# A decoder with a sparse expert stage: the first main slot made ready by tile 14, the second slot's rows from two loads, and the last two outputs in two buffers

### What is the reference?

```python
x = x + attn(layernorm(x), w_qkv, w_proj)        # 16 heads of 32, rope, softmax over the tile
x = x + wkv(w, u, layernorm(x), ctx_2048)        # k = layernorm(x), v = ctx: a recurrence along the tokens
x = x + ffn(layernorm(x), Wg, W1, W2, W3)

# ffn: 8 experts, each token goes to its best 2
scores = einsum('btd,ed->bte', x, Wg)
topk_s, topk_i = top_k(scores, 2)
probs = softmax(topk_s)
for e in range(8):                               # hidden width 352
    h = silu(x @ W1[e].T) * (x @ W2[e].T)
    y += w[..., e:e+1] * (h @ W3[e].T)
```

### What was edited?

- Expert 0's count is raised a second time, to 512, once tile 14 is counted. The fourth slot of expert 0, the first main slot, is thus complete with tile 14's entries; its rows are loaded by `main_rows`, and `first_gather` waits for fifteen tiles instead of sixteen.
- The second main slot is either expert 0's next or expert 1's first. The first rows of both are loaded (`tokens`, `other_row`), and `second_id` chooses by expert 0's number of main slots.
- The outputs of the last two slots are scaled into two buffers (`x3n` with `ids_end`, and `o_sb` with `ids_out`); the transfers still follow one another.
- The order of the work from tile 12 on is rewritten on PE, ACT, DVE, POOL and SP, and the first layer norm's statistics of some groups move to other steps.

```diff
             def first_gather():
-                pool.wait_ge(s["x3_out"], 16 * B)
+                pool.wait_ge(s["x3_out"], 16 * (B - 1))
                 pool.wait_ge(s["m_idg"], 1)
-                pool.wait_ge(s["m_xT"], 1)
+                pool.wait_ge(s["m_xT"], 3)
                 gather()
...
-            def scatter(j):
+            def scatter(j, rows=o_sb, ids=ids_out, end=False):
 
                 wait_prev(pool, s["held_y"], j - EARLY)
                 pool.wait_ge(s["m_yok"], j + 1)
+                if end:
+                    pool.wait_ge(s["m_sc"], 16 * j)
                 carry(1, s["held_y"])
...
             enter(15)
             scatter_early(1)
-            first_gather()
-            scatter_early(2)
             second_gather()
             third_gather()
+            scatter_early(2)
...
+            def main_rows():
+                sp.wait_ge(s["entry_out"], 32 * (B - 1))
+                sp.wait_ge(s["zero_ok"], 1)
+                sp.dma_start(tokens[:, 0:1, :], slot_rows[:, EARLY:EARLY + 1, :]).then_inc(s["first_in"], 16)
+
             def slot_rows_in(e):
 
                 if e == 0:
                     sp.wait_ge(s["entry_out"], 32 * B)
-                    sp.wait_ge(s["zero_ok"], 1)
-                    a = 0
+                    sp.dma_start(tokens[:, 1:B - EARLY, :], slot_rows[:, EARLY + 1:B, :]).then_inc(s["tokens_in"], 16)
+                    sp.dma_start(other_row[:], slot_rows[:, B:B + 1, :]).then_inc(s["tokens_in"], 16)
...
             x3_to_rows(15)
+            main_rows()
             load_second(0)
             slot_rows_in(0)
+            slot_rows_in(1)
             load_second(1)
-            for e in range(1, E):
+            for e in range(2, E):
                 slot_rows_in(e)
...
@@ PE, the end of the order @@
+            early_turn_h(2)
             rank(6)
-            early_turn_h(2)
+            main_x()
             totals()
+            main_gate_up()
             early_down(2)
-            main_x()
-            main_gate_up()
             pe.wait_ge(s["tab_set"], 1)
             slots(pe, moe)
...
@@ DVE @@
-            def fill_up():
-
-                dve.wait_ge(s["cnt_ps"], 1)
-                v.tensor_tensor(short[:], at["full"], att[:, 2, 48:48 + E], ALU.subtract).then_inc(s["short_ok"], 1)
-                dve.wait_ge(s["short_ok"], 1)
+            def fill_up(r, goal):
+
+                dve.wait_ge(s["cnt_ps"], r + 1)
+                v.tensor_tensor(short[:], at[goal], att[:, 2, 48:48 + E], ALU.subtract).then_inc(s["short_ok"], 1)
+                dve.wait_ge(s["short_ok"], 2 * r + 1)
...
             def second_id():
+
                 dve.wait_ge(s["tokens_in"], 32)
-                v.tensor_copy(idg[:, 1:2], tokens[:, 1, 0:1]).then_inc(s["m_idg"], 1)
+                then(v.tensor_tensor(choice[:, 0:1], other_row[:, 0, 0:1], tokens[:, 1, 0:1], ALU.subtract))
+                then(v.scalar_tensor_tensor(out=choice[:, 1:2], in0=cnt[:, 0:1], scalar=1.5, in1=choice[:, 0:1], op0=ALU.is_lt, op1=ALU.mult))
+                v.tensor_tensor(idg[:, 1:2], tokens[:, 1, 0:1], choice[:, 1:2], ALU.add).then_inc(s["m_idg"], 1)
...
                 if M2:
+                    rows, ids = o_sb, ids_out
                     dve.wait_ge(s["m_y"], k - 1)
-                    wait_prev(dve, s["m_sc"], 16 * (k - 2))
-                    v.tensor_scalar(ids_out[:], tokens[:, bass.ds(k - (EARLY + 2), 1), 0], 0.0, None, ALU.add)
-                    v.tensor_scalar(o_sb[:], att[:, 0, :], tokens[:, bass.ds(k - (EARLY + 2), 1), 1], None, ALU.mult).then_inc(s["m_yok"], 1)
+                    if X:
+                        wait_prev(dve, s["m_sc"], 16 * (k - 2))
+                    elif M1:
+                        rows, ids = x3n, ids_end
+                        dve.wait_ge(s["m_xT"], EARLY + 2)
+                    else:
+                        dve.wait_ge(s["m_sc"], 16 * (k - 3))
+                    v.tensor_scalar(ids[:], tokens[:, bass.ds(k - (EARLY + 2), 1), 0], 0.0, None, ALU.add)
+                    v.tensor_scalar(rows[:], att[:, 0, :], tokens[:, bass.ds(k - (EARLY + 2), 1), 1], None, ALU.mult).then_inc(s["m_yok"], 1)
...
@@ DVE, the end of the order @@
             add_x2(15)
             stats_3(15)
-            place_group(5)
+            fill_up(1, "fuller")
             norm_3(15)
-            rest_of(dve, 0, 0)
-            rest_of(dve, 0, 1)
+            early_h(2)
+            rest_of(dve, 0, 3)
+            first_id()
             take_scores(15)
             choose(15)
             pick_group(6)
             count(6)
-            early_h(2)
             weigh_group(6)
             place_group(6)
+            rest_of(dve, 0, 0)
+            rest_of(dve, 0, 1)
+            low_x(EARLY)
             slots_per_expert()
+            second_id()
             slot_table()
-            first_id()
+            third_id()
+            main_h()
             rest_of(dve, 1, 0)
-            low_x(EARLY)
-            second_id()
             rest_of(dve, 1, 1)
-            third_id()
             rest_of(dve, 1, 2)
             rest_of(dve, 1, 3)
-            main_h()
```

More of the change, by code:

```diff
@@ L34 @@
 CONSTS = [("ident", P), ("cosq", HD), ("sinq", HD), ("cos", HD), ("sin", HD), ("iota", NS), ("tri", P), ("ones", P), ("thr", 128),
-          ("base", 8), ("full", 8), ("entry", 64)]
+          ("base", 8), ("full", 8), ("fuller", 8), ("entry", 64)]
 def wait_prev(eng, sem, n):
@@ L103, in decoder @@
         begins = sb("begins", [P, E], I32)
+        other_row = sb("other_row", [P, 1, 2])
+        choice = sb("choice", [P, 2])
         nslot = sb("nslot", [P, 1], I32)
@@ L109, in decoder @@
         ids_out = sb("ids_out", [P, 1], U32)
+        ids_end = sb("ids_end", [P, 1], U32)
         holdp = sb("holdp", [P, 3])
@@ L287, in enter @@
                     pool.wait_ge(s["table_in"], 16)
-                if e == 11:
-                    pool.wait_ge(s["first_in"], 16)
+                if e == 11 or e == B - 1:
+                    pool.wait_ge(s["first_in"], 16 if e == 11 else 32)
                 pool.wait_ge(s["dest_ok"], g + 1)
@@ L362, in carry @@
                 nc.gpsimd.tensor_tensor(holdp[:, c:c + 1], holdp[:, 2:3], holdp[:, 2:3], ALU.add).then_inc(sem, 1)
-            def scatter(j):
+            def scatter(j, rows=o_sb, ids=ids_out, end=False):
                 wait_prev(pool, s["held_y"], j - EARLY)
                 pool.wait_ge(s["m_yok"], j + 1)
+                if end:
+                    pool.wait_ge(s["m_sc"], 16 * j)
                 carry(1, s["held_y"])
-                nc.gpsimd.indirect_dma_start(out, bass.IndirectOffsetOnAxis(ap=ids_out[:], axis=0), o_sb[:], None,
+                nc.gpsimd.indirect_dma_start(out, bass.IndirectOffsetOnAxis(ap=ids[:], axis=0), rows[:], None,
                                              compute_op=ALU.add).then_inc(s["m_sc"], 16)
@@ L380, in moe @@
                 if M2 and not (isinstance(k, int) and k < EARLY + 3):
-                    scatter(k - 3)
+                    if M1 or X:
+                        scatter(k - 3)
+                    else:
+                        scatter(k - 3, x3n, ids_end, True)
                 if M2:
@@ L384, in _ @@
             enter(9)
-            y_rows(12)
             split_o(14)
             enter(10)
+            y_rows(12)
             add_ctx(13)
             gather_early(0)
-            y_rows(13)
+            gather_early(1)
             add_ctx(14)
-            gather_early(1)
             split_o(15)
             gather_early(2)
-            enter(11)
+            y_rows(13)
             y_rows(14)
             add_ctx(15)
+            enter(11)
             enter(12)
-            y_rows(15)
-            scatter_early(0)
             enter(13)
             enter(14)
+            y_rows(15)
+            first_gather()
+            scatter_early(0)
             enter(15)
             scatter_early(1)
-            first_gather()
-            scatter_early(2)
             second_gather()
             third_gather()
+            scatter_early(2)
             pool.wait_ge(s["x2_out"], 16 * 11)
@@ L414, in _ @@
             n = pool.value_load(nslot[0:1, 0:1], min_val=E - 3, max_val=NS - 4) + (EARLY + 3)
-            scatter(n - 1)
+            scatter(n - 1, end=True)
             pool.wait_ge(s["m_sc"], 16 * n)
@@ L474, in slot_rows_in @@
                     sp.wait_ge(s["entry_out"], 32 * B)
-                    sp.wait_ge(s["zero_ok"], 1)
-                    a = 0
+                    sp.dma_start(tokens[:, 1:B - EARLY, :], slot_rows[:, EARLY + 1:B, :]).then_inc(s["tokens_in"], 16)
+                    sp.dma_start(other_row[:], slot_rows[:, B:B + 1, :]).then_inc(s["tokens_in"], 16)
                 else:
                     sp.wait_ge(s["begins_ok"], 1)
-                    sp.wait_ge(s["tokens_in"], 16 * e)
+                    sp.wait_ge(s["tokens_in"], 16 * (e + 1))
                     a = sp.value_load(begins[0:1, e:e + 1], min_val=1, max_val=NS - 1)
```

(185 more changed lines are left out.)

7 lines of the change are left out of this document (4 added, 3 removed).

### What did one profiled run look like?

How to read it: one execution, slowest core, us unless ns; L and a number is a source line. 1 busy time by engine, 2 the same in 40 slices (tenths; PEclk the granted TensorE clock), 3 DMA queues, 4 the chain that set the end, 5 groups by cost and what they waited for, 6 DMA issues and landing times.

```text
span 657.1 us, 15276 instructions
## 1 busy us (share of the span) xinstructions
PE 599.3 (91%) x4551; PEld 506.2 (77%) x4552; DVE 452.7 (69%) x948; ACT 375.4 (57%) x858; POOL 286.9 (44%) x274
## 2 busy tenths in 40 slices
PE   3999999999999999999978874999999999999980
PEld 2777787878877787888856543899999999999970
DVE  4675889999989999989999975353535453544430
ACT  4666788887788778877787852242415332424210
POOL 1222133321344433335664454274756574748331
PEclk9999999999999999999999966999999999999996
DMA  8700020112111131112143145665656583844432
GB/s 315 293 2 1 34 65 34 49 50 65 46 54 50 50 94 73 49 50 66 35 134 128 50 116 140 192 150 142 145 148 148 144 217 67 218 76 82 78 51 29
DMA packets 26767, 64.50 MB, mean 98 GB/s; under 512 B 5328, under 2 KB 5328, under 8 KB 24656
## 3 DMA queue, kind: packets, MB, share of 16 engines
q1 hardware_dynamic: 17328, 44.19, 19.7%
q0 software_dynamic: 9392, 19.70, 16.1%
HBM read 45.24 MB, written 18.78 MB: 97 GB/s over the span
## 4 chain that ended last, share of the span: by engine, by line
PE 81%; issue 5%; DVE 4%; DMA 4%; POOL 2%; ACT 2%; SPq 0%; POOLq 0%; DVEq 0%; ACTq 0%
PE qk_ps L542 12%; PE qk_ps L544 11%; PE qk_ps L543 11%; PE t L548 7%; PE att L629 4%; PE vp L542 4%; PE vp L544 4%; PE vp L543 4%; PE att L542 3%; PE att L543 3%; PE att L544 3%; PE att L634 3%; PE att L621 3%; PE qk_ps L548 2%; PE att L640 2%
## 5 line engine op out<-in xcount | busy, mean ns | idle before, releaser
L542 PE MATMUL qk_ps<-wbig,xnT_hi 128*128 (+2 forms) x400 | 146.3, 366 | 10.9 <-issue 5.0
L544 PE MATMUL qk_ps<-wbig,xnT_lo 128*128 (+2 forms) x400 | 139.6, 349 | 0.0
L543 PE MATMUL qk_ps<-wbig,xnT_hi 128*128 (+2 forms) x400 | 139.5, 349 | 0.0
L542 PEld LDWEIGHTS qk_ps<-wbig,xnT_hi 128*128 128x128 f32 x400 | 76.2, 191 | 18.4 <-issue 14.1
L544 PEld LDWEIGHTS qk_ps<-wbig,xnT_lo 128*128 128x128 f32 x400 | 76.2, 191 | 5.9
L543 PEld LDWEIGHTS qk_ps<-wbig,xnT_hi 128*128 128x128 f32 x400 | 76.6, 191 | 4.1
L261 POOL TENSOR_TENSOR yT<-num,rden 128x512 f32<-128x512 f32 x16 | 21.1, 1321 | 126.1 <-issue 112.3
L913 ACT ACTIVATE scratch<-att,nb 128x128 f32<-128x128 f32 x256 | 73.4, 393 | 2.7 <-DVE nb L1304 2.7
L1118 ACT ACTIVATE kA<-qk_ps 128x352 f32<-128x352 f32 x34 | 15.7, 463 | 89.2 <-PE qk_ps L544 89.2
L1625 DVE TENSOR_TENSOR qT<-qk_ps,kA 128x352 f32<-128x352 f32 x34 | 17.8, 524 | 70.0 <-ACT kA L1118 70.0
L369 POOL DMA_INDIRECT y_out<-o_sb,ids_out x34 | 54.7, 1608 | 5.7 <-issue 4.9
(11 more groups left out here) (198 smaller groups left out, 1503.9 us busy)
## 6 DMA issues: line engine op xcount, KB each, us to landing
wraw<-w_moe SPq DMA_DIRECT2D x16, 1088.0 KB, 5.3
vT<-ctxT SPq DMA_DIRECT2D x16, 256.0 KB, 2.7
ctx_rows<-ctx SPq DMA_DIRECT2D x16, 256.0 KB, 2.9
y_out<-xres SPq DMA_DIRECT2D x16, 256.0 KB, 2.1
x3n_rows<-x3n SPq DMA_DIRECT2D x16, 256.0 KB, 2.0
xres<-x SPq DMA_DIRECT2D x2, 1536.0 KB, 13.9
scratch<-w_qkv SPq DMA_DIRECT2D x4, 512.0 KB, 7.4
scratch<-w_qkv SPq DMA_DIRECT2D x1, 1024.0 KB, 10.4
```

Source lines behind the costliest of these rows:

```text
L542: pe.matmul(dst, hi[:, k, :], w_hi, start=first, stop=False)
L543: pe.matmul(dst, hi[:, k, :], w_lo, start=False, stop=False)
L544: return pe.matmul(dst, lo[:, k, :], w_hi, start=False, stop=last)
```

### How fast was the old version?

| what | value |
|---|---|
| time, median of 3 | 658.33 us (657.77 to 658.89) |
| the profiled execution's own time | 658.8 us |
| its span in the profile | 657.1 us |
| PE busy | 599.3 us, 91% of the span |
| DVE busy | 452.7 us, 69% |
| ACT busy | 375.4 us, 57% |
| POOL busy | 286.9 us, 44% |
| PE in the chain that ended last | 81% |
| PE busy, 325 to 335 us | 7.92 of 10 us, granted clock 1.00 |
| PE busy, 385 to 395 us | 7.37 of 10 us, granted clock 0.67 |
| PE busy, 395 to 405 us | 2.88 of 10 us, granted clock 0.67 |
| PE busy, 425 to 640 us | 212.81 of 215 us, granted clock 1.00 |

### What was expected?

From 330 to 412 us chains of waits, not TensorE's work, were taken to set the pace. From 658.3 us, 5.5 (8.5 less about 3) and 2.2 for the output buffers gave 650.6 us, range 646.5 to 655.5.

### Did it help?

Slower: a run takes 1.3% more time than it did.

| | time, median | ratio to the kernel before (95% interval) |
|---|---|---|
| before, 4 runs | 658.61 us | 1 |
| changed, 4 runs | 669.0 us (666.34 to 671.23) | 1.0126 (1.0075 to 1.0176) |

By the ratio the change makes the kernel about 8 us slower (the medians are 10.4 us apart); the forecast was 650.6 us. The profiled execution took 666.34 us, span 664.6 us, and is the lowest of its four. The kernel before, run again beside the experiments, spread from 657.2 to about 666 us, so small differences can be read from the intervals only. One such repeat, of 773.74 us at a mean granted clock of 0.742, is left aside. Single profiles spread too: the three with the old order of work compute tile 15's places at 389.09, 391.60 and 392.92 us, the five with the new order at 398.35 to 400.61. The two groups are clear of each other, but a difference of 2 us between two profiles is not.

What follows compares the result with a forecast made beforehand.

Steps and rivals of the forecast that it cites:

- way to the other side: VectorE's new order between tiles 13 and 15 delays tile 15 by some 3 us; with one more slot, about 660 us.
- slower: Whole kernel: the outcome that the change makes it slower, given a chance of 0.05.
- The second slot's product 8.5 us earlier: Start of the second main slot: about 406.5 instead of 415.0 us, 8.5 us gained at most.
- 3 us taken back: Second slot's start: weight remainders (2.49 us) and the later third early down product reduce 8.5 to 5.5 us.
- the down product ahead of expert 1's second weight half: Third early down product, 4.74 us, follows the first main slot's gate and up; expert 1's second half loads only after it.
- The two remainders between the places and the slot counts: Two of VectorE's weight remainders, 2.49 us, now stand between tile 15's places and the slot counts.
- Two buffers at the end, 2.2 us: Last two outputs: scaling overlaps the landing, each leaves about 1.1 us earlier, 2.2 us together.
- One more slot, 6.7 us, as the other side: Expert slots: raising expert 0 to 512 opens one more slot at 6.7 us; with tile 15's delay, about 660 us.

### Why was the prediction wrong?

**The main cause of the measured outcome is the rewritten order of work, which makes tile 15 late.** In the profiles, tile 15's places in the experts' lists are computed at 398.35 us instead of 391.60, and 6.75 of the 7.55 us by which the last output is late are there already. With the new order but the first main slot bound to tile 15 again, the kernel took 671.47 us beside 662.2 (ratio 1.0133, places at 400.21), as slow as the changed kernel (1.0126). With the old order and the independence it took 661.13 beside 661.72 (0.9986). The order is 1.4 to 1.7% of the time (1.0126 / 0.9986 = 1.014, with the gain of the two output buffers counted in; 1.0133 / 0.9961, the ratio with these buffers alone, = 1.017); the independence is nothing that can be measured in either order, with intervals of 0.3 to 0.6% to each side. These two differences also hold the moved statistics, and the second of them the second raise of the count, which were not run by themselves. The traces clear the statistics: with them moved, TensorE starts tile 15's attention scores at 330.8 to 331.2 us in five profiles, without at 331.6 to 332.2 in three. The kernel bound to tile 15 again lost 3.4 us more in its hand-over (26.77 us from the places to the second slot's product, before 23.39), so not all of its 1.0133 is the lateness.

- *The step that failed: the forecast let tile 15 come as in the kernel before, and named 3 us of delay only as a way to the other side.* It summed the gain from the end of the chain on and read the long reordering as neutral. In it, VectorE runs tile 14's recurrence (scan at 356.62 instead of 361.00) ahead of tile 15's residual (364.53 instead of 358.66), and tile 15 is 5.4 us late at its running maximum (371.02 against 365.63). Then it places tiles 13 and 14, with a wait of 1.79 us, before tile 15's recurrence: the scan starts at 380.38 instead of 372.20, and GpSimd's product that ends the recurrence at 387.31 instead of 377.68. The delay at the places is 6.75 us. In the three profiles with the old order this running maximum starts at 364.39 to 367.98, in the five with the new order at 370.67 to 373.70. Which moves make the delay is read from the traces; no run moved one alone. The way to the other side had the place right (VectorE between tiles 13 and 15), but it put the delay at under half its size, and "slower" got a chance of 0.05.

- *The second slot's product 8.5 us earlier, less 3 us taken back.* That meant 14.9 us from tile 15's places to the product (406.5 - 391.6), 17.9 with the 3. Measured: 24.72, before 23.39. The 9.8 us above 14.9 are 5.6 until its input is turned (416.19 - 398.35 = 17.84, where the forecast took the first slot's 403.81 - 391.60 = 12.21) and 4.2 from the turn to the product (6.88 instead of 2.7). The term "about 3 us" was mis-sized. Of its parts, the down product ahead of expert 1's second weight half was named rightly. The two remainders between the places and the slot counts were not a part of it: after them VectorE still waited 5.31 us for rows. Missed were three things: tile 15's entries met the load of expert 1's first weight half (5.75 instead of 2.1 us); the third load of slot rows (4.10 us, where the one before it took 1.65) and the second slot's gather (6.0 us) met the load of the second half; and VectorE worked 4.9 us on remainders of expert 1's weights ahead of the second slot's input.

- *Where the gain of the independence went.* The first main product did start early: 401.92 instead of 406.50 with a later tile 15. But the steady loop can only begin when the second and third slots' inputs are there, and these hang on tile 15. With three moves behind tile 15's places (the third load of slot rows ahead of expert 1's second weight half, and VectorE's work on the first slot's product and the second slot's input ahead of expert 1's remainders) the kernel took 670.02 us beside 662.2. The second slot's product came 3.2 us sooner after the places, but a later gather took 8.46 us beside weight loads, TensorE waited 2.65 us for it, and the gain was gone by the last output (233.42 us from that product instead of 228.97). With only the load of expert 1's first weight half issued earlier, tile 15's entries landed in 2.3 us, but the time was 669.74 beside 661.72, nothing gained: the third load of slot rows stood in SyncE's order behind the second half, which waits for the early down product, and was issued at 413.46.

- *Two buffers at the end, 2.2 us.* Right in mechanism and, within the noise, in size. Alone in the kernel before they shortened the way from the second slot's product to the last output from 229.50 to 227.50 us, and the time was 657.07 beside 661.72 (ratio 0.9961, 0.9922 to 1.0000). In the changed kernel 1.1 of these 2.0 us are taken back by its third slot, 7.88 us after the second instead of 6.74, at first at the low clock.

- *One more slot, 6.7 us, as the other side.* It did not come; the outputs are 34 in both.

What stays open: how the 6.75 us divide between the single moves of the new order, and which of them, undone alone, would win time back.

### What carries over to other kernels?

When a change both breaks a dependence and rewrites the order, follow the last link of the old chain (here tile 15, from its residual to its places) through the new order first, engine by engine, before any gain behind it is counted. Freeing the first of several items helps only if the next ones come earlier too; look for what item two waits for. In-order queues hide such waits: a short load behind a weight load that waits for a product is as late as the product, and mending one such place moves the wait to the next.

### What did the runs show of the hardware that was not expected?

TensorE's clock differs between executions in stretches that run the same instructions. Windows of the kernel before, and of the kernel with the old order and only the independence added, over early products that both share:

```profile
350.00:355.00 5.00, 5.00 (x20) 3.35 (x20) 4.41 (x12) 3.37 (x8) 2.75 (x3) 1.00 0.58 203
```

```profile
350.00:355.00 5.00, 5.00 (x12) 3.22 (x13) 4.09 (x10) 3.37 (x8) 2.38 (x3) 0.50 0.55 193
```

TensorE is busy for all 5 us in both, with a short wait just ahead of each (0.66 and 0.55 us), but has a granted clock of 1.00 in one and 0.50 in the other: 2.4 and 1.2 GHz. In the second, VectorE waited 2.21 us for TensorE's projection product of tile 15, and took it at 361.01 instead of 358.66; tile 15's places came 1.3 us later (392.92 against 391.60). The kernel before does not get the same clock each time either: its mean over the whole run was 0.973 in a repeat of 657.55 us and 0.959 in one of 665.94. Such stretches fit the spread of the kernel before, 657.2 to about 666 us, though no run shows that they are its only cause. The Trainium skill, "TensorE: Matmul & The Clock Gate", section "Part 1: The HAM clock gate", describes a clock gate with two states, 1.2 and 2.4 GHz; the stretches of 0.50 and 1.00 agree.
